# Layer 2 of a two-layer graph network: adjacency as the moving operand for four blocks at once

## What was changed

The operands of layer 2's aggregation change places. G is loaded into TensorE as weights, in four pieces of 128 columns for each block of G (two halves of the features, high and low part), and the adjacency bytes of four blocks, 512 columns, move. The result stands transposed in two banks for each group of four blocks, so the 32-bit transpose of each block falls away. ScalarE and VectorE split the result into a high and a low 16-bit part, and the linear layer becomes six 16-bit matmuls of 256 columns a block, with W1 split in the prologue (a new copy on ScalarE and two new instructions on VectorE, the first of which now releases the bank that the first projection waits for). The factor d of the row is applied with the bias. The self loop is added to the adjacency bytes in layer 1, by VectorE, before each pair is stored; ScalarE makes the diagonal tile at its start. The last group is aggregated as two pairs of blocks, and the last two rows are normalised together. The reloads of a group's two buffers are queued together, ahead of the four row stores of that group.

```diff
-        w1T = sb("w1T", [P, KD, D])
+        w16 = sb("w16", [P, 3, KD, D], F16)
+        w1_guard = sb("w1_guard", [P, 1])
+        diagonal = sb("diagonal", [P, 2, P], U16)
...
-        AT8 = M.rearrange("p b n -> p (b n)").bitcast(F8).rearrange("p (a n two) -> p a n two", a=AB, two=2)
-        hm = A[:, 0, 0:D]
-        hmT = A[:, 0, D:2 * D].rearrange("p (k n) -> p k n", k=KD)
-        th = A[:, 0, 2 * D:3 * D]
+        AT8 = M.rearrange("p b n -> p (b n)").bitcast(F8).rearrange("p (a n) -> p a n", a=AB)
+        hm16 = A[:, 0, :].bitcast(F16).rearrange("p (b s k n) -> p b s k n", b=2, s=2, k=KD)
+        hm16_rows = hm16.rearrange("p b s k (c r l) -> p b s k c l r", c=2, l=2)
...
-        HT_BANK, LIN_BANK = E[0][:, 0:CH], E[0][:, CH:PC]
+        DEG_BANK = E[0][:, 0:CH]
+        HB = [[E6[:, (2 * b + k) * CH:(2 * b + k + 1) * CH] for k in range(KD)] for b in range(2)]
+        LIN = [E[2][:, b * CH:b * CH + D] for b in range(2)]
...
             def store_pair(i, dest):
 
-                sp.wait_ge(u_ready, 2 * (i + 1))
+                sp.wait_ge(diag_added, i + 1)
                 sp.sem_inc(sp_passed, 1)
                 sp.dma_start(dest, U[:, :]).then_inc(u_stored, 16)
...
-            with sp.Fori(0, NB - 4 * AB + 1, 2 * AB) as j0:
-                for k in range(2 * AB):
-                    j = j0 + k
-                    if k % 2:
-                        sp.wait_ge(ag_done, j + 1)
-                        sp.sem_inc(sp_passed, 1)
-                        load_transposed(k // 2, adj8[bass.ds(j0 * (P // 2) + (AB + k // 2) * P, P), :])
-                    store_row(j, k % 2, out_rows[bass.ds(j, 1)].rearrange("a p d -> (a p) d"))
-            for j in range(NB - 2 * AB, NB):
+            def reload(g, c, source):
+                sp.wait_ge(ag_done, g + 1)
+                sp.sem_inc(sp_passed, 1)
+                load_transposed(c, source)
+
+            with sp.Fori(0, NQ - 3, 2) as g0:
+                for q in range(2):
+                    for c in range(2):
+                        reload(g0 + q, 2 * q + c, adj8[bass.ds((g0 + q) * 2 * P + (AB + c) * P, P), :])
+                    for j in range(4):
+                        store_row(4 * (g0 + q) + j, j % 2,
+                                  out_rows[bass.ds(4 * (g0 + q) + j, 1)].rearrange("a p d -> (a p) d"))
...
-            def hm_transpose(j):
-                pe.wait_ge(hm_ready, j + 1)
+            def linear(j, c):
+
+                if not (isinstance(j, int) and j < 2):
+                    pe.wait_ge(lin_biased, j - 1)
+                for n, (k, s, m) in enumerate((k, s, m) for k in range(KD) for s, m in ((0, 0), (0, 1), (1, 2))):
+                    last = nc.tensor.matmul(LIN[c % 2], hm16_rows[:, c // 4, s, k, c % 4 // 2, c % 2, :],
+                                            w16[:, m, k, :], start=(n == 0), stop=(n == 3 * KD - 1))
+                last.then_inc(lin_ready, 1)
+
+            def aggregate_tile(b, jj):
+
                 for k in range(KD):
-                    last = nc.tensor.transpose(HT_BANK[:, k * P:(k + 1) * P], hm[:, k * P:(k + 1) * P], ident[:, :])
-                last.then_inc(hmt_ready, 1)
-
-            def hm_linear(j, first=False):
-                pe.wait_ge(hmt_copied, j + 1)
-                if not first:
-                    pe.wait_ge(lin_biased, j)
-                for k in range(KD):
-                    last = nc.tensor.matmul(LIN_BANK[:, 0:D], hmT[:, k, :], w1T[:, k, :],
-                                            start=(k == 0), stop=(k == KD - 1))
-                last.then_inc(lin_ready, 1)
-
-            def aggregate_tile(c, jj):
-
-                return nc.tensor.matmul(O[c % 2][:, :], AT8[:, c // 2, jj * P:(jj + 1) * P, c % 2], G[:, jj, :],
-                                        start=(jj == 0), stop=(jj == NB - 1))
-
-            def aggregate(j, c, between):
-
-                if c % 2 == 0:
-                    pe.wait_ge(at_loaded[c // 2], 2 * (j - c) + 16)
-                pe.wait_ge(o2_read, j - 1)
-                pe.sem_inc(ag_passed, 1)
+                    for s in range(2):
+                        last = nc.tensor.matmul(
+                            HB[b][k], G[:, jj, s * D + k * P:s * D + (k + 1) * P],
+                            AT8[:, 2 * b:2 * b + 2, jj * 2 * P:(jj + 1) * 2 * P],
+                            start=(jj == 0 and s == 0), stop=(jj == NB - 1 and s == 1))
+                return last
+
+            def aggregate(g, b, early=False):
+
+                for c in range(2):
+                    pe.wait_ge(at_loaded[2 * b + c], 8 * (g - b) + 16)
+                if not early:
+                    pe.wait_ge(hb_split, 2 * (g - 1))
+                    pe.sem_inc(ag_passed, 1)
                 for jj in range(NB):
-                    last = aggregate_tile(c, jj)
-                    for at, i, first in between:
-                        if jj == at:
-                            hm_transpose(i)
-                        if jj == at + 4:
-                            hm_linear(i, first)
+                    last = aggregate_tile(b, jj)
+                    if jj == 6:
+                        pe.wait_ge(hb_split, 2 * g)
+                    if jj in (6, 12, 18, 24):
+                        linear(4 * (g - 1) + jj // 6 - 1, 4 * (1 - b) + jj // 6 - 1)
                 last.then_inc(ag_done, 1)
 
 
-            pe.wait_ge(o_read, NB - 1)
+            pe.wait_ge(w1_split, 1)
             pe.wait_ge(at_loaded[0], 16)
-            for jj in range(NB + LEAD):
-                if jj < NB:
-                    pe.wait_ge(g_split, jj + 1)
-                    last = aggregate_tile(0, jj)
-                if jj == NB - 1:
-                    last.then_inc(ag_done, 1)
-                if jj == LEAD:
-                    pe.wait_ge(o_read, NB)
-                if jj >= LEAD:
-                    last = aggregate_tile(1, jj - LEAD)
+            pe.wait_ge(at_loaded[1], 16)
+            for jj in range(NB):
+                pe.wait_ge(g_split, jj + 1)
+                last = aggregate_tile(0, jj)
             last.then_inc(ag_done, 1)
-            aggregate(2, 2, [(8, 0, True), (NB - 8, 1, False)])
-            for j in range(3, 2 * AB):
-                aggregate(j, j, [(8, j - 1, False)])
-            with pe.Fori(2 * AB, NB - 2 * AB + 1, 2 * AB) as j0:
-                for c in range(2 * AB):
-                    aggregate(j0 + c, c, [(8, j0 + c - 1, False)])
-            hm_transpose(NB - 1)
-            hm_linear(NB - 1)
+            aggregate(1, 1, early=True)
+            with pe.Fori(2, NQ - 3, 2) as g0:
+                for b in range(2):
+                    aggregate(g0 + b, b)
+            aggregate(NQ - 2, 0)
+
+            def aggregate_pair(c, linears):
+
+                pe.wait_ge(at_loaded[2 + c], 8 * (NQ - 2) + 16)
+                for jj in range(NB):
+                    for k in range(KD):
+                        for s in range(2):
+                            last = nc.tensor.matmul(
+                                HB[1 - c][k][:, 0:2 * P], G[:, jj, s * D + k * P:s * D + (k + 1) * P],
+                                AT8[:, 2 + c, jj * 2 * P:(jj + 1) * 2 * P],
+                                start=(jj == 0 and s == 0), stop=(jj == NB - 1 and s == 1))
+                    if jj == 7:
+                        pe.wait_ge(hb_split, 2 * (NQ - 1) + 2 * c)
+                    if jj >= 7 and (jj - 7) % 6 == 0 and linears:
+                        linear(*linears.pop(0))
+                last.then_inc(ag_done, 1)
+
+            pe.wait_ge(hb_split, 2 * (NQ - 2))
+            aggregate_pair(0, [(NB - 8 + c, c) for c in range(4)])
+            aggregate_pair(1, [(NB - 4 + c, 4 + c) for c in range(2)])
+            pe.wait_ge(hb_split, 2 * (NQ + 1))
+            for c in range(2, 4):
+                linear(NB - 4 + c, 4 + c)
...
+            act.wait_ge(consts, 7)
+            for l in range(2):
+                nc.scalar.activation(diagonal[:, l, :], ident[:, :], ACT.Copy, scale=BYTE_ONE * 256.0 ** l
+                                     ).then_inc(diagonal_ready, 1)
             copy_group(0, 0, first=True)
...
-            nc.scalar.copy(w1T[:, :, :], S4[0].rearrange("p (k n) -> p k n", k=KD)).then_inc(wt_copied, 1)
+            nc.scalar.activation(w16[:, 0, :, :], S4[0].rearrange("p (k n) -> p k n", k=KD), ACT.Copy,
+                                 scale=W1_SCALE).then_inc(w1_high, 1)
...
-            def copy_hmT(j):
-                act.wait_ge(hmt_ready, j + 1)
-                nc.scalar.copy(hmT[:, :, :], HT_BANK[:, 0:D].rearrange("p (k n) -> p k n", k=KD)
-                               ).then_inc(hmt_copied, 1)
-
-            def tanh(j):
+            def high_hm(g, b):
+                act.wait_ge(ag_done, g + 1)
+                if not (isinstance(g, int) and g < 2):
+                    act.wait_ge(lin_ready, 4 * (g - 1))
+                for k in range(KD):
```

(205 more changed lines are left out.)

## The program it belongs to

```python
# layer 1: attention over all nodes, with the adjacency as mask
node_att = softmax(x @ node_w, axis=0)
h = x @ edge_w
edge_att = softmax(where(adj > 0, h @ h.T, -9e15), axis=1)
x = layernorm(x + adj * (node_att * edge_att) @ (x @ weight) + bias)
# layer 2: normalised adjacency with self loops
A = adj + eye(n)
d = sum(A, axis=0) ** -0.5
Hm = (d[:, None] * A * d[None, :]) @ x
x = layernorm(x + tanh(Hm @ W.T + b))
```

## Baseline

| | |
|---|---|
| median of three runs | 1023.78 us (1022.83 to 1024.16) |
| the profiled execution's own time | 1023.92 us |
| its span | 1022.1 us |
| TensorE matmul busy | 980.8 us, 96% of the span |
| VectorE, ScalarE, GpSimd busy | 768.6, 616.0, 161.7 us |
| the chain that ended last, by engine | PE 91%, DVE 3%, issue 2%, ACT 2%, DMA 1% |
| first matmul on an adjacency tile of layer 2 | at 749.05 us |
| first reader of the last aggregation | at 1006.12 us |
| VectorE busy between 850 and 900 us | 28.15 of 50 us |
| last three transposing loads of adjacency, from 742.80 us | 15.29 us on the queue |

### One profiled run, no edit

One profiled execution on the slowest core, in us unless ns is written; L12 is line 12 of the kernel. 1 busy time (PEld: TensorE's weight loads), 2 busy tenths in 40 slices (PEclk: granted clock), 3 DMA queues, 4 the chain that ended last, 5 costly groups with the idle time before them and its releaser, 6 DMA issues.

```text
span 1022.1 us, 17499 instructions
## 1 busy us (share of the span) xinstructions
PE 980.8 (96%) x5192; PEld 520.8 (51%) x5192; DVE 768.6 (75%) x1994; ACT 616.0 (60%) x792; POOL 161.7 (16%) x495
## 2 busy tenths in 40 slices
PE   5996999999999999999999999999899999999994
PEld 3752555555555555555555555555445555555552
DVE  1766798988988789889898898878975555555554
ACT  3566788888787878888888878788651101001010
POOL 1001121222213312132122221331120000000000
PEclk9998999999999999999999999999999999999997
DMA  5258999988999889899998899988874342433200
GB/s 195 83 165 205 248 224 205 237 223 225 241 209 250 228 206 242 218 248 224 203 237 223 226 240 210 251 226 208 186 153 79 77 98 62 97 76 78 56 21 17
DMA packets 357872, 181.51 MB, mean 178 GB/s; under 512 B 334546, under 2 KB 347604, under 8 KB 347604
## 3 DMA queue, kind: packets, MB, share of 16 engines
q1 hardware_dynamic: 357844, 181.17, 72.8%
HBM read 76.29 MB, written 20.97 MB: 95 GB/s over the span
## 4 chain that ended last, share of the span: by engine, by line
PE 91%; DVE 3%; issue 2%; ACT 2%; DMA 1%; SPq 0%; POOL 0%; ACTq 0%; DVEq 0%; POOLq 0%
PE s_E L418 31%; PE s_O L478 21%; PE s_O L431 20%; PE s_O L433 10%; PE s_E L472 3%; PE s_E L360 2%; PE s_O L368 1%; PE s_E L368 1%; PE s_E L348 1%; DVE s_junk L779 1%; PE s_E L464 1%; ACT s_negs L627 1%; ACT s_U L635 1%; DVE s_M L849 1%; SPq L307 0%
## 5 line engine op out<-in xcount | busy, mean ns | idle before, releaser
L418 PE MATMUL s_E<-s_hT,s_hI 128*128 128x512 f16 x1536 | 338.6, 380 | 9.2 <-DVE s_piecemax L837 9.2
L431 PE MATMUL s_O<-s_sup,s_PT 128*128 128x512 f16 x1024 | 334.6, 379 | 2.7 <-DMA s_PT<-s_X 2.7
L433 PE MATMUL s_O<-s_sup,s_PT 128*128 128x256 f16 x1024 | 279.1, 273 | 0.0
L418 PEld LDWEIGHTS s_E<-s_hT,s_hI 128*128 128x128 f16 x1536 | 150.5, 98 | 188.8 <-DVE s_piecemax L837 8.1
L478 PE MATMUL s_O<-s_hT,s_M 128*128 128x512 f16 x1024 | 231.8, 379 | 1.5 <-DVE s_x L940 0.8
L651 ACT ACTIVATE s_M<-s_M,s_negmax 128x1024 f32<-128x1024 f32 x128 | 145.5, 1137 | 58.4 <-DVE s_negmax L844 58.4
L779 DVE SCALAR_TENSOR_TENSOR s_junk<-s_A 128x1024 f16<-128x1024 f32 x128 | 164.3, 1284 | 0.0
L431 PEld LDWEIGHTS s_O<-s_sup,s_PT 128*128 128x128 f16 x1024 | 100.2, 98 | 123.6 <-issue 3.0
L478 PEld LDWEIGHTS s_O<-s_hT,s_M 128*128 128x128 fp8e4 x1024 | 100.0, 98 | 113.1 <-DVE s_hT L1022 2.3
L837 DVE CUSTOM_DVE_ANT_0 s_M<-s_E,s_negs 128x1024 f32<-128x1024 f32 x128 | 156.3, 1222 | 0.0
L661 ACT ACTIVATE s_M<-s_M 128x1024 f16<-128x1024 f32 x96 | 101.5, 1057 | 65.1 <-DVE s_M L849 57.7
(11 more groups left out here) (118 smaller groups left out, 736.9 us busy)
## 6 DMA issues: line engine op xcount, KB each, us to landing
s_A<-in_adj_dram SPq DMA_DIRECT2D x64, 1024.0 KB, 5.2
adj<-s_U SPq DMA_DIRECT2D x16, 1024.0 KB, 8.3
s_PT<-in_x_dram SPq DMA_DIRECT2D x8, 512.0 KB, 3.6
s_x<-in_x_dram SPq DMA_DIRECT2D x1, 4096.0 KB, 16.8
out_dram<-s_A SPq DMA_DIRECT2D x32, 128.0 KB, 1.7
s_PT<-s_M SPq DMA_TRANSPOSE x96, 4.6
s_PT<-s_X SPq DMA_TRANSPOSE x32, 4.4
s_PT<-in_L_gnn_edge_w_dram SPq DMA_DIRECT2D x1, 256.0 KB
```

Of the source, the lines that this page charges most:

```text
L418: last = nc.tensor.matmul(E[w % NE][:, half * CH:(half + 1) * CH], hI[:, b, s, k, :], hT[:, m, k, col:col + CH], start=(n == 0), stop=(n = ...
L431: nc.tensor.matmul(O[b][:, :], PT[:, w, t * P:(t + 1) * P], sup[:, j, :], start=(j == 0), stop=False)
L433: last = nc.tensor.matmul(O[b][:, 0:D], PT[:, w, PC + t * P:PC + (t + 1) * P], sup[:, j, 0:D], start=False, stop=(j == NB - 1))
```

## Expected

The prediction took layer 2 to be bounded by TensorE, its matmuls following without gaps. Its terms, 1023.8 - 10.7 + 5.2 + 0.5, were summed to about 1018 us, range 1010 to 1024.

## On the chip

About level: a run takes 0.28% less time than it did.

| | before | after |
|---|---|---|
| median, 17 runs each | 1023.78 us | 1021.23 us |
| ratio after to before | | 0.9972, 95% interval 0.9966 to 0.9979 |
| the profiled execution's own time | 1023.92 us | 1020.41 us |
| its span | 1022.1 us | 1018.5 us |
| identity tile begun on GpSimd (the first transposes wait for it) | 11.5 us | 11.0 us |

The kernel is faster by 2.55 us. The table cuts the span into stretches. From the identity tile to the first score matmul it takes 58.4 us before and 63.3 after, 4.9 longer. The score matmuls of layer 1 begin over 654.5 and 654.6 us: the loop costs the same, diagonal adds and all. Layer 2 up to the first reader of its last aggregation takes 257.0 and 243.8 us, 13.2 shorter.

A forecast was written before the change was run, and what follows sets the result against it.

The forecast's parts named there:

- Layer 2's gain: Layer 2's loop and last group: cheaper blocks and a faster feed, less new waits and narrower matmuls, together about 10.7 us gained.
- cheaper transposes and linear layers: Layer 2, each of 32 blocks: six 16-bit matmuls replace 32-bit transposes and linear layer, saving about 0.43 us each, 13.8 us.
- the ramp: Start of layer 2: the feed of the first two blocks, paced by G before, gains about 0.7 us.
- new waits and narrow matmuls: Layer 2 costs: 1 us for the second adjacency load, 0.8 for narrower matmuls, 2 for VectorE falling behind.
- The wait in the last group: Layer 2: VectorE falls behind its short halves, costing 2 us.
- the 1 us of waiting for the second adjacency load: Layer 2: waiting for the second adjacency load was reckoned to cost 1 us.
- The narrow matmuls: Layer 2's last group: its narrower matmuls were reckoned to cost 0.8 us.
- The start: Prologue: ScalarE's first copy waits 2.1 us, the first projection waits for the W1 split; TensorE projects 5 us later, cost 5.2.
- nothing behind could recover: Prologue: nothing behind TensorE's start of projecting, 5 us later, has room to recover that delay.
- The step that failed: Layer 1: the diagonal adds fit into VectorE's idle time and cost 0.5 us at most.
- The way to slower that the forecast named: Pair stores behind the diagonal meet the weights' transposes; TensorE waits 1 us in each of 16 pairs, 1034 us; slower 0.10.

## Review

### Why the prediction was wrong

The forecast was 1018 us, a gain of 5.8; its own terms add up to 1018.8, a gain of 5.0. Measured were 1021.23 us and 2.55. The direction held, the size did not, and the direction held with some luck: layer 2 gained 2.5 us more than forecast, without which hardly anything would have been left of the gain.

- **Layer 2's gain** was forecast as 10.7 us: 13.8 from cheaper transposes and linear layers, 0.7 at the ramp, less 3.8 of new waits and narrow matmuls. The loop with its last group became 13.2 us shorter. That the adjacency matmuls cost the same with 8-bit data moving was right: 28 of them took 6.04 us both ways. The Trainium skill, "TensorE: Matmul & The Clock Gate", section "Weight-path perf modes — Fast Weight Load (FWL) and DoubleRow", says that 8-bit operands run no faster than 16-bit ones without a special mode, and the trace agrees: 0.2157 us each, whichever side has the 8-bit operand. The linear layer took 0.66 us a block in place of 1.09, as forecast. The ramp, where the first rows of G pace the first blocks, gave about 2 us, not 0.7. That is an estimate: of the 257.0 us before, 220.9 of adjacency matmuls and 31 blocks of 1.09 leave 2.3; of the 243.8 after, 221.2 of adjacency matmuls, 30 blocks of 0.66 and 2.5 of waiting leave 0.3. The wait in the last group was 2.5 us, not 2; the 1 us of waiting for the second adjacency load did not come, as layer 2 started so late that the data were there. The narrow matmuls, forecast at 0.8, took 0.109 us each and cost about 0.3 (256 of them, against 128 at 0.2157).
- **The start** was forecast to cost 5.2 us: the first copy behind the constants and the diagonal, and the first projection behind the split of W1. With the start alone put back, the kernel took 1016.01 us, 5.2 less. In the profiles of all kernels, the first score matmul stands 57.6 to 59.0 us behind the identity tile with the old start and 62.5 to 64.1 with the new one. The waits were named rightly, and the first projection began 4.8 us later, counted from the identity tile. That the sum came out is in part luck, as two terms that it lacked nearly cancel: that projection took 1.8 us longer, and 1.7 us came back at the last one, though the forecast had said that nothing behind could recover.
- **The step that failed** is the one on the diagonal adds, that they fit into VectorE's idle time and cost at most 0.5 us. They do fit: from the first score matmul to the last it takes 654.5 us before and 654.6 after. But the last pair's store waits for the last of them, and VectorE reaches that one only behind the last row maximum; the store left 2.8 us after its bytes were ready, not 0.1. In the one issue queue the first adjacency reload, which brings the first stored pair back for layer 2, waited for that store, and the transposes of the last row's weights stood behind the reload. TensorE idled 5.0 us ahead of the last product of layer 1 in place of 2.7, and was then granted 1.2 GHz for some 6 us, which cost another 2.9. The way from the last score matmul to layer 2 became 5.5 us longer. **The main cause of the small gain is this queue, together with the start**: with only the first reload put ahead of the last store, the kernel took 1014.82 us, 4.9 us less by the ratios; with the start put back as well, 1009.80 us, 10.9 less, which is about the 10.4 lost in the two places.
- **The way to slower that the forecast named**, stores that meet the transposes and cost TensorE 1 us in each of 16 pairs, named the right transfers and had the way and the count wrong. Fifteen pairs cost nothing; the sixteenth cost 5.5 us, because only behind that one a reload waits for the store, and the transposes wait behind the reload. With the last pair stored without its diagonal, as early as before, TensorE's idle time went back to 2.7 us and the clock stayed at 2.4 GHz, and the kernel took 1018.64 us. That this returned 2.7 us and not 5 has two causes that the trace shows: 1.3 us of waiting for the second adjacency load, and 1.5 us lost in the last group, where the clock fell to 0.61 behind a wait of 2.5 us that the changed kernel has as well, there without a fall.

### What to carry to other kernels

Where a change moves work behind another engine, follow what waits for it through the issue queue, and at the loop's end above all: in the loop the slack hid the later store, at its end the queue passed it to the bottleneck. A queue in order turns a late store into a late load; a transfer that needs nothing of the store belongs ahead of it. And price an idle stretch of TensorE with the clock after it, not with its length alone.

### What had not been expected

- What idle time did to the clock: ahead of layer 1's last product, over the runs, TensorE kept the granted clock at 1.00 after 0.5, 2.5 and 2.7 us of idle time, had a mean of 0.72 in the six microseconds after 3.6, and 0.50 and 0.53 after 5.0 and 5.9. So 2.3 us more of waiting cost 5.2 us in all.
- The length of the idle time alone does not tell what the clock does. The wait of 2.5 us in layer 2's last group is the same in all seven kernels with the new layer 2. Behind it the clock stayed at 1.00 in four of them and fell to between 0.57 and 0.61 for some 4 us in three, which made their layer 2 1.5 to 1.7 us longer.
- The same holds at the last projection of the prologue, behind 2.15 us of idle time in every kernel: it took 4.44 us before and 2.75 after the change, which gave back 1.7 us of what the start had lost. All four kernels with the new start took 2.75 us there; of the four with the old one, three took 4.29 to 4.44 and one 2.75. What decides isn't settled.
- The releaser that the profile names can be the wrong one: in the changed kernel the 5.0 us stood under VectorE's residual, while with the start put back the same wait of 5.9 us stood under the transposing DMA. Changing the order of the queue settled it: with the first reload ahead of the last store, TensorE started 4.4 us before that residual ended.
